# A DLRM tower on eight cores: first layer in five steps, packed pairs in 126 rows, interaction weights of 59 columns

### What does this kernel compute?

```python
# 26 embedding rows of 128 values for each sample, and one dense row of 128
e = jnp.stack([tbl_f[ids[:, f]] for f in range(26)], axis=1)
combined = jnp.concatenate([e, r_dense_x[:, None, :]], axis=1)      # (B, 27, 128)
interact = jnp.einsum('bfd,bgd->bfg', combined, combined)           # all products of features
z = interact[:, triu_i, triu_j]                                     # the 351 pairs
h = jnp.concatenate([z, r_dense_x], axis=1)                         # (B, 479)
h = jnp.maximum(h @ W_top1 + b_top1, 0.0)                           # 512
h = jnp.maximum(h @ W_top2 + b_top2, 0.0)                           # 256
y = h @ W_top3                                                      # 1
```

### Which lines change?

- Three steps in place of four are direct, so 12 features in place of 16 go by groups, and 15 features (the dense one and 14 others) in place of 11 are packed. Their 105 pairs lie in five rectangles of 56, 36, 16, 9 and 9 products, 126 rows in place of 100. Each half tile has five DMAs in place of one.
- `rest` is now 14 x 14 in `raw`, in the place of hot tables that are done with, and no longer 10 x 10 in `emb`.
- The first layer has five matmuls in place of six, and its weights are loaded with one step less (1280 KB in place of 1536 KB).
- An interaction matmul's weights are 59 columns (27 of one sample, 5 of padding, 27 of the next) in place of 64; the direct copies read and write 27 partitions in place of 32.

```diff
--- before.py
+++ after.py
@@ -74,10 +74,15 @@
 
 
 
-NDIRECT = 4
+NDIRECT = 3
 FIRST_DIRECT = NF + 1 - NQ * NDIRECT
-NREST = FIRST_DIRECT - 1
-assert NREST * NREST <= P
+REST_A, REST_B = range(0, FIRST_DIRECT - 1), range(1, FIRST_DIRECT)
+REST_BLOCKS = [(range(0, 7), range(7, 15)), (range(0, 6), range(1, 7)), (range(7, 11), range(11, 15)),
+               (range(7, 10), range(8, 11)), (range(11, 14), range(12, 15))]
+REST_ROW = [sum(len(a) * len(b) for a, b in REST_BLOCKS[:n]) for n in range(len(REST_BLOCKS) + 1)]
+NREST = REST_ROW[-1]
+assert NREST <= P and all(any(a in rows and b in columns for rows, columns in REST_BLOCKS)
+                          for b in REST_B for a in range(b))
 REST, DENSE = NDIRECT, NDIRECT + 1
 NSTEP = NDIRECT + 2
 NPAIR = NF * (NF + 1) // 2
@@ -148,7 +153,10 @@
 WEIGHT_PARTS, WEIGHT_WIDTH = laid_out(w2=NH1 * H2, w3=NH2, b1=NH1, b2=NH2)
 
 W1_TABLES = [3, 4, 5]
-assert NSTEP * H1 == sum(NCH[t] for t in W1_TABLES) * P
+assert NSTEP * H1 <= sum(NCH[t] for t in W1_TABLES) * P
+
+REST_TABLES = [6, 8]
+assert all(NCH[t] + NCH[t + 1] >= len(REST_B) for t in REST_TABLES)
 
 SPREAD_PARTS, SPREAD_WIDTH = laid_out(ids=BLK + 2, weights=NHOT * P // 2)
 
@@ -187,7 +195,7 @@
         hot = [sb(f"hot{k}", [P, BLK * max(sum(NCH[t] for t in pair_tables(j)) for j in range(k, NPAIR_HOT, NPLACE))],
                   F32R) for k in range(NPLACE)]
 
-        rest = [emb[s][0:NREST, 0:NREST, :] for s in range(NTILE)]
+        rest = [raw[0:len(REST_A), CH0[t]:CH0[t] + len(REST_B), :] for t in REST_TABLES]
         early_sb = sb("early_sb", [P, EARLY_WIDTH])
         ident_sb, dense_t = (early_sb[:, EARLY_PARTS[name]] for name in ("ident", "dense_t"))
 
@@ -197,8 +205,8 @@
         h1, z, h2 = (spare[:, SPARE_PARTS[name]].rearrange("p (k b) -> p k b", b=BLK) for name in ("h1", "z", "h2"))
         weights_sb = sb("weights_sb", [P, WEIGHT_WIDTH])
         w2_sb, w3_sb, b1_sb, b2_sb = (weights_sb[:, WEIGHT_PARTS[name]] for name in ("w2", "w3", "b1", "b2"))
-        w1_sb = raw[:, CH0[W1_TABLES[0]]:CH0[W1_TABLES[-1] + 1], :].rearrange("p c e -> p (c e)").rearrange(
-            "p (k h) -> p k h", h=H1)
+        w1_sb = raw[:, CH0[W1_TABLES[0]]:CH0[W1_TABLES[-1] + 1], :].rearrange("p c e -> p (c e)")[
+            :, 0:NSTEP * H1].rearrange("p (k h) -> p k h", h=H1)
         w2_sb = w2_sb.rearrange("p (m h) -> p m h", h=H2)
         y = sb("y", [1, BLK])
 
@@ -313,8 +321,10 @@
                 for part in range(NPART):
                     sp.wait_ge(rest_by_vector[s], part + 1)
                     sp.wait_ge(rest_by_scalar[s], part + 1)
-                    sp.dma_start(z[0:NREST * NREST, REST, part_cols(s, part)], rest[s][:, :, part_cols(0, part)]
-                                 ).then_inc(rest_in[s][part], 16)
+                    for n, (rows, columns) in enumerate(REST_BLOCKS):
+                        sp.dma_start(z[REST_ROW[n]:REST_ROW[n + 1], REST, part_cols(s, part)],
+                                     rest[s][rows[0]:rows[-1] + 1, columns[0] - 1:columns[-1], part_cols(0, part)]
+                                     ).then_inc(rest_in[s][part], 16)
 
             sp.wait_ge(y_by_scalar, 1)
             sp.wait_ge(y_by_vector, 1)
@@ -357,7 +367,7 @@
             for c in quadrants:
                 row = P // NPART * part + PART * c
                 last = copy(rest[s][:, :, row:row + PART],
-                            dot_slots(s, PART * part, PART)[QUAD * c:QUAD * c + NREST, :, c % 2, 0:NREST
+                            dot_slots(s, PART * part, PART)[QUAD * c:QUAD * c + len(REST_A), :, c % 2, 0:len(REST_B)
                                                          ].rearrange("a i b -> a b i"))
             last.then_inc(done, 1)
 
@@ -367,9 +377,9 @@
                 row = P * s + P // NPART * part + PART * c
                 for j in range(NQ):
                     b = direct_feature(j, 0) - 1
-                    last = copy(z[QUAD * j:QUAD * (j + 1), 0:NDIRECT, row:row + PART],
+                    last = copy(z[QUAD * j:QUAD * j + NF + 1, 0:NDIRECT, row:row + PART],
                                 dot_slots(s, PART * part, PART)[
-                                    QUAD * c:QUAD * (c + 1), :, c % 2, b:b + NQ * (NDIRECT - 1) + 1:NQ
+                                    QUAD * c:QUAD * c + NF + 1, :, c % 2, b:b + NQ * (NDIRECT - 1) + 1:NQ
                                 ].rearrange("a i b -> a b i"))
             last.then_inc(done, 1)
 
@@ -550,8 +560,9 @@
                     for h in range(2):
                         b = P * s + 2 * QUAD * h + 2 * i
                         last = nc.tensor.matmul(
-                            dot_slots(s, i, 1)[2 * QUAD * h:2 * QUAD * (h + 1), 0, :, :],
-                            embT[:, b:b + 2, :].rearrange("d e f -> d (e f)"), embT[:, b:b + 2, 1:NF + 1],
+                            dot_slots(s, i, 1)[2 * QUAD * h:2 * QUAD * h + PITCH + NF + 1, 0, :, :],
+                            embT[:, b:b + 2, :].rearrange("d e f -> d (e f)")[:, 0:PITCH + NF + 1],
+                            embT[:, b:b + 2, 1:NF + 1],
                             start=True, stop=True)
                 last.then_inc(interacted[s], 1)
 
@@ -562,8 +573,8 @@
                 for k in range(NDIRECT):
                     nc.tensor.matmul(bank, w1_sb[:, k, columns], z[:, k, samples], start=False, stop=False)
                 for part in range(NPART):
-                    pe.wait_ge(rest_in[s][part], 16)
-                nc.tensor.matmul(bank, w1_sb[0:NREST * NREST, REST, columns], z[0:NREST * NREST, REST, samples],
+                    pe.wait_ge(rest_in[s][part], 16 * len(REST_BLOCKS))
+                nc.tensor.matmul(bank, w1_sb[0:NREST, REST, columns], z[0:NREST, REST, samples],
                                  start=False, stop=True).then_inc(h1_full[s], 1)
 
             def second_layer(s, n):
@@ -643,9 +654,11 @@
             b = direct_feature(j, k)
             for a in range(b):
                 w1_laid[k, QUAD * j + a] = w1[pair_row(*sorted((ORDER[a], ORDER[b])))]
-    for b in range(1, NREST + 1):
-        for a in range(b):
-            w1_laid[REST, NREST * a + b - 1] = w1[pair_row(*sorted((ORDER[a], ORDER[b])))]
+    for (rows, columns), first in zip(REST_BLOCKS, REST_ROW):
+        for n, a in enumerate(rows):
+            for k, b in enumerate(columns):
+                if a < b:
+                    w1_laid[REST, first + len(columns) * n + k] = w1[pair_row(*sorted((ORDER[a], ORDER[b])))]
     spread = np.zeros((SPREAD_ROWS, NHOT, P), np.float16)
     for t in range(NHOT):
         spread[t, t] = 1
```

### Where does the old version spend its time?

One profiled execution on the slowest core, in us unless ns is written; L12 is line 12 of the kernel. 1 busy time (PEld: TensorE's weight loads), 2 busy tenths in 40 slices (PEclk: granted clock), 3 DMA queues, 4 the chain that ended last, 5 costly groups with the idle time before them and its releaser, 6 DMA issues.

```text
span 77.1 us, 1651 instructions; the slowest of 8 cores (75.2 to 77.1 us)
## 1 busy us (share of the span) xinstructions
PE 64.2 (83%) x644; PEld 58.4 (76%) x644; DVE 45.4 (59%) x126; ACT 38.6 (50%) x82; POOL 38.2 (50%) x56
## 2 busy tenths in 40 slices
PE   0019299999999999778998998859699999999990
PEld 0006077888889999677997897849499999999960
DVE  1064995060699799999999930009799971011130
ACT  3307700530693698993579631107999981110211
POOL 1037888877888887888888887720000000000000
PEclk9999999999999999999999999999999999999999
DMA  1799989999999999995111111210001000000000
GB/s 24 223 285 312 288 298 322 306 287 331 336 332 319 328 325 297 396 342 204 47 34 34 43 34 34 55 47 13 0 13 22 13 13 0 0 9 0 0 0 1
DMA packets 2840, 11.49 MB, mean 149 GB/s; under 512 B 1188, under 2 KB 1317, under 8 KB 2193
## 3 DMA queue, kind: packets, MB, share of 16 engines
q1 hardware_dynamic: 1882, 9.38, 37.9%
q0 software_dynamic: 896, 1.84, 8.6%
q10 hardware_dynamic: 55, 0.18, 1.0%
HBM read 11.29 MB, written 0.00 MB: 146 GB/s over the span
## 4 chain that ended last, share of the span: by engine, by line
PE 77%; issue 7%; DVE 5%; DMA 4%; ACT 3%
PE dots L533 18%; PE dots L539 12%; PE dots L541 11%; PE dots L552 11%; PE dots L563 9%; PE dots L545 5%; PE dots L571 5%; DMA ids_lim<-ids_cold 4%; DVE hot L461 4%; PE dots L561 3%; PE dots L566 2%; ACT embT L393 2%; PE dots L577 1%; PE dots L511 1%; ACT behind L382 1%
## 5 line engine op out<-in xcount | busy, mean ns | idle before, releaser
L349 POOL DMA_INDIRECT emb<-tbl,ids_ok x28 | 30.2, 1080 | 11.9 <-DVE ids_ok L447 4.6
L461 DVE TENSOR_SCALAR hot<-behind 128x512 fp32r<-128x512 f16 (+1 forms) x54 | 19.5, 433 | 5.0 <-PE dots L533 3.2
L539 PE MATMUL dots<-hot,tab_hi 128*128 128x256 f32 x82 | 20.6, 291 | 0.5 <-issue 0.5
L541 PE MATMUL dots<-hot,tab_lo 128*128 128x256 f32 x82 | 19.9, 282 | 0.0
L539 PEld LDWEIGHTS dots<-hot,tab_hi 128*128 128x128 f32 x82 | 15.6, 191 | 0.9 <-issue 0.9
L541 PEld LDWEIGHTS dots<-hot,tab_lo 128*128 128x128 f32 x82 | 15.7, 191 | 0.0
L533 PE MATMUL dots<-hot,raw 128*128 128x256 f32 x48 | 13.7, 452 | 1.5 <-DVE hot L461 1.5
L471 DVE TENSOR_TENSOR tab_lo<-raw,tab_hi 128x640 fp32r<-128x640 f32 (+1 forms) x18 | 12.6, 758 | 2.8 <-ACT tab_hi L388 2.8
L533 PEld LDWEIGHTS dots<-hot,raw 128*128 128x128 f32 x48 | 10.9, 232 | 4.0 <-DVE hot L461 2.0
L393 ACT COPY embT<-dots 128x256 f32<-128x256 f32 x12 | 7.6, 633 | 11.9 <-PE dots L541 5.5
L388 ACT CAST tab_hi<-raw 128x1280 fp32r<-128x1280 f32 (+1 forms) x9 | 10.8, 1200 | 5.2 <-DMA raw<-hot_tables 5.2
(11 more groups left out here) (31 smaller groups left out, 45.1 us busy)
## 6 DMA issues: line engine op xcount, KB each, us to landing
raw<-hot_tables SPq DMA_DIRECT2D x2, 1280.0 KB
raw<-hot_tables SPq DMA_DIRECT2D x1, 1664.0 KB
raw<-hot_tables SPq DMA_DIRECT2D x1, 1536.0 KB, 11.7
raw<-w SPq DMA_DIRECT2D x1, 1536.0 KB
raw<-hot_tables SPq DMA_DIRECT2D x2, 512.0 KB, 4.1
weights_sb<-weights SPq DMA_DIRECT2D x1, 516.0 KB
emb<-tbl,ids_ok POOLq DMA_INDIRECT x28
early_sb<-early SPq DMA_DIRECT2D x1, 192.0 KB
```

The source lines that it names most:

```text
L349: nc.gpsimd.indirect_dma_start(emb[s][:, n, :], None, cold_tables[n], bass.IndirectOffsetOnAxis(ids_ok[:, s, n:n + 1], 0),).then_inc(gathe ...
L461: last = nc.vector.tensor_scalar(hot[j % NPLACE][:, BLK * at:BLK * (at + len(ts))].rearrange("p (t b) -> p t b", b=BLK), behind[:, ts[0]:t ...
L539: nc.tensor.matmul(bank[:, 0:BLK], high_of(t)[:, c, :], hot_chunk(t, c), start=(c == 0), stop=False)
L541: last = nc.tensor.matmul(bank[:, 0:BLK], low_of(t)[:, c, :], hot_chunk(t, c), start=False, stop=(c == NCH[t] - 1))
```

### How long did it take before?

| what | before |
|---|---|
| time, median of 3 (lowest to highest) | 79.78 us (79.44 to 80.06) |
| the profiled execution's own time | 79.27 us |
| span of its slowest core (of the 8: 75.2 to 77.1) | 77.1 us |
| TensorE matmul busy | 64.2 us, 83% of the span |
| VectorE, ScalarE, GpSimd busy | 45.4, 38.6, 38.2 us |
| chain that ended last: TensorE | 77% of the span |
| its first-layer direct steps, line 563 | 9% |
| its interaction matmuls, line 552 | 11% |

### Faster or slower?

Change in run time: +6.3%.

The changed kernel takes 84.73 us (84.28 to 85.34) where the kernel before takes 79.62 us beside it: a ratio of 1.063, 95% interval 1.053 to 1.073. The forecast was 77.9 us, faster; the kernel became 6% slower. Some executions of any of these kernels run in a slower state of the chip: the medians and ranges given here include them, the ratios and their intervals leave them out.

A forecast was written before the change was run, and what follows sets the result against it. The prediction took TensorE to set the end, without a gap from the last interaction matmuls to the output. It wrote 79.78 - 1.8 - 0.4 + 0.3 = 77.3, then put the likeliest case at 77.9 us, range 77.0 to 79.8.

The forecast's parts named there:

- the price of an issue: SyncE's DMA queue: 0.29 us plus 5 ns a row, so five issues with 126 rows take about 2.0 us, 1.3 more.
- I add 0.3 us of waiting: TensorE's first layer: the packed pairs land about when needed or slightly later, slack used up, adding 0.3 us.
- strongest rival: SyncE's queue: every issue costs 0.78 us whatever its rows, twenty end at 69.9, time 84.3 us; slower by over 1%: 0.11.
- Traffic and landing about 1.5 us behind an issue's end: DMAs of the packed pairs: 1.5 us after issue end, so tile 0's land at 60.2 us, tile 1's at 64.9.
- One direct step less, 1.8 us: TensorE's first layer: two records of 0.11 us fewer in each of eight blocks, 1.8 us saved, all on the path.
- Weights of 59 columns in place of 64: Interaction matmuls: if weight loads pace them, at most 2.4 ns saved on 256 records, 0.6 us; 0.4 us counted.
- The copies trade evenly: ScalarE and VectorE: the rest copy grows, eight direct copies shrink; the last rest copy still ends near 61.3 us.
- The addition on record: Forecast sum: 79.78 - 1.8 - 0.4 + 0.3, written as 77.3 us; likeliest case then put at 77.9 us.

### Why was the prediction wrong?

- Main cause: each half tile's packed pairs go out by five DMAs on one queue in place of one. An issue takes 0.67 to 0.96 us there, 0.77 in the median, and one of 9 rows hardly less than one of 56, so that the twenty fill the queue from 54.3 to 70.4 us. The packed pairs of the second tile ("the rest of tile 1") land at 71.5 us, about 7 us after TensorE would otherwise want them (58.95 + 0.2 + four blocks of 1.12 + 0.9 = 64.5). With one of the five DMAs alone, four of the five rectangles of pairs left out, the changed kernel took 76.99 us, against 79.21 before; with all five 84.73 against 79.62. With the kernel before cut into five DMAs for each half tile and nothing else changed, it took 83.07 us, against 79.21. That it is the queue and not the transfers is shown by the same twenty DMAs issued from two engines, SyncE three and GpSimd two of each five: 77.88 us.
- The step that failed is the price of an issue. The prediction took 0.77 us for 100 rows and 0.29 us for the output's single row, drew a line through them (0.29 us plus 5 ns a row), and got 2.0 us for the five issues of a half tile. They took 4.0 us with their gaps. The two points differed in more than rows: the short one went to HBM, and one row within SBUF alone costs 0.57 us; 14 rows cost 0.77 and 56 rows 0.82. At 2.0 us a half tile's issues end before the next half tile is ready, 2.3 us later; at 4.0 us each half tile adds to a backlog, and that is what made the loss large. From this estimate followed "I add 0.3 us of waiting"; the waits were 5.2 us, and a lowered clock behind the first of them took up 1.8 us more that would else have been waiting too (four blocks from 63.6 to 69.9 us, 6.3 us in place of 4.5).
- The prediction named the right mechanism as its strongest rival, every issue at its full 0.78 us whatever its rows, and gave "slower by over 1%" a chance of only 0.11, although its own 0.78 us for 100 rows fits a fixed price just as well. The rival's sum was the queue's end at 69.9, the landing at 71.4 and 84.3 us in all; the trace has 70.4, 71.5 and 84.73 us. That the landing agrees so well is in part luck: the rival left out the gaps and the longer first issue, and counted the landing 0.5 us too late behind the issue's end.
- Traffic and landing about 1.5 us behind an issue's end: too long. The last 9 rows landed 1.75 us after their issue started and 1.0 us after it ended. In the kernel before, the traffic of the first packing DMA, issued from 54.33 to 55.28 us, ran from 55.9 to 56.5 us. This erred to the side of waiting and made no part of the loss.
- One direct step less, 1.8 us: right. The eight blocks of TensorE's first layer took 9.13 us in place of 10.92 where nothing held them up (one DMA for each half tile), 1.79 us less.
- Weights of 59 columns in place of 64, at most 2.4 ns on each of 256 records, 0.4 us counted: right in size. The last 128 records take 3.67 us in place of 3.94, 2.1 ns each, and the kernel with one DMA for each half tile gained 2.2 us in all, the 1.8 of the step and 0.4. The 2.1 ns fits a stage paced by its weight loads, but no kernel had this part alone, so that pacing is not shown.
- The copies trade evenly: right. On VectorE a rest copy grew from 311 to 377 ns and a direct copy shrank from 216 to 199, and in a half tile there are two and eight of them. The last rest copy ended at 61.2 us, against 61.3 before.
- The addition on record is a slip: its terms, 79.78 - 1.8 - 0.4 + 0.3, give 77.9 and not 77.3. The prediction then went from 77.3 to 77.9 for what the small terms might fail to give. So its 77.9 is by luck the right sum of its terms, with no such allowance in it.
- The twenty DMAs from two engines bear on a rule. The Trainium skill, "DMA: Bandwidth & Descriptors", section "Issuing engines are not separate DMA queues", says that DMAs started by several engines share the same 16 DMA engines and that this saves only the time to initiate them, "which is usually small relative to the DMA itself". That time is indeed what the two engines saved, 6.9 us here. But it is not small for this shape: the issue took 0.73 us of the 1.75 us from its start to the landing, and a row of twenty adds up to 15.4 us without the gaps.

What stays open is what in a DMA within SBUF makes its issue dear. Among those measured, 2 x 10 rows took 0.62 us, 4 x 4 took 0.68, 3 x 3 took 0.74 to 0.77, 10 x 10 took 0.78, so neither rows nor bytes order them. A single rearranged DMA for all five rectangles was not tried.

### What carries over to other kernels?

Count DMAs by their issues before counting bytes: where one queue sends many small ones late in a kernel, its time is the number times the issue's own duration in the trace, compared with the pace at which the work is made ready. Take that duration from an issue with the same kind of source and target, treat it as fixed unless rows of different size show otherwise, and do not join two unlike DMAs by a line. Look at whether a view counts a landing from the start or the end of the issue. When a DMA is to be cut into pieces, look for a second engine that is idle and can issue, or let one issue cover more.

### What was not expected of the hardware?

- Issue durations on SyncE's queue are nearly free of size: 9 rows of 256 bytes (2.2 KB) 0.74 to 0.77 us, 56 rows (14 KB) 0.80 to 0.96 us, the same rectangles at twice the bytes 0.68 to 0.95 us. In the cases measured they are dearer within SBUF than from HBM: 0.57 us for a single row and 0.77 us for 14, against 0.47 us for 7 rows from HBM. GpSimd's own part in issuing 9 rows took 0.565 us in the median, and they landed 1.8 us after its start (1.6 to 2.6).
- A short wait can have a second price. In the kernel with five DMAs for a whole tile, the slowest core stood 1.7 us without a matmul, and the granted clock of its next 4.1 us was 0.58, with the two records of a matmul at 0.43 us in place of 0.22, the level of 1.2 GHz in place of 2.4:

```profile
59.00:60.70 1.70, 0.00 (x0) 1.00 0.02 5
60.70:64.80 4.10, 4.09 (x22) 0.58 0.08 15
64.80:70.60 5.80, 5.80 (x55) 1.00 0.02 3
```

  Its 22 records took 4.1 us where 22 at full clock take 22 x 0.11 = 2.4 us: there the wait of 1.7 us cost another 1.7. The other seven cores of the same execution waited 1.7 to 1.8 us at the same place and kept a clock of 1.00. With waits of 0.4 to 0.8 us, in the kernel whose DMAs two engines issue, the clock stayed at 1.00 on all cores. The Trainium skill, "TensorE: Matmul & The Clock Gate", section "HAM oscillation — how this bites in real kernels", tells of loops that start slow again after each wait for a DMA; the changed kernel agrees at its first wait: 3.5 us of waiting, and behind it a clock of 0.58 on the slowest core and below 0.75 on all eight. Its second wait, of 1.7 us, was followed by the full clock on that core (pairs of records of 0.22 us from 72.1 us on), as after the wait of 1.7 us on most cores above. What decides after a wait of that length is not shown.
